# First edge stage of a two-layer graph network: four attribute sums by node as one matmul of 128 x 416

### What does this kernel compute?

```python
h = relu(layernorm(x))
h_s, h_v = lin(h)                        # 64 scalars, 32 x 3 vector components a node
w = silu(edge_scalars @ fc_w1 / 8) @ fc_w2 / 8        # 224 weights an edge
w1, w2, w3, w4, w5 = split(w, [64, 128, 160, 192])
es, ev = h_s[src], h_v[src];  e0, e1 = edge_attr[:, :1], edge_attr[:, 1:4]
m_s1 = w1 * es * e0
m_s2 = w4 * einsum('eci,ei->ec', ev, e1) / sqrt(3)
m_v1 = (w2 * es)[:, :, None] * e1[:, None, :]
m_v2 = w3[:, :, None] * ev * e0[:, :, None]
m_v3 = w5[:, :, None] * cross(ev, e1) / sqrt(2)
agg = segment_sum(concat(m...), dst)     # then linear maps, gates, residual, second layer
```

### What does the change do?

The sixteen products of a group (four attributes x four tiles, each 32 weight columns by the 160 product columns that this attribute needs) become four, one a tile: all 128 columns of `ST` by all 416 columns of `PR`. `PR` has 13 blocks of 32 columns and not 14, in another order, and VectorE makes them in three operations for two tiles instead of six. `pS`, the carry and `W` have 416 columns and not 160; a row of T is 4 x 416 with the attributes in the order 1, 2, 3, 0, of which 1248 columns in the middle are cleared and read. Products of blocks and attributes that no message needs are now summed and stored too.

```diff
-ATTR = 5 * V
-TROW = 4 * ATTR
-PRODUCTS = 14 * V
-TAKEN = ((9, 1), (2, 1), (0, 2), (0, 1))
+SPAN = 13 * V
+TROW = 4 * SPAN
+UNUSED = 5 * V
+USED = 3 * SPAN + 5 * V - UNUSED
+PRODUCTS = 13 * V
+ORDER = (1, 2, 3, 0)
+W3, W1, W4, W2, W5 = 0, 3, 5, 8, 10
...
 def edge_products(nc, out, w, g):
...
-    mult(out[:, :, 9 * V:11 * V], w[:, :, 0:S], g[:, :, 0:S])
-    mult(out[:, :, 2 * V:6 * V].rearrange("p n (h z c) -> p n h z c", h=2, z=2)[:, :, :, 0, :], comps(w[:, :, S:2 * S]), comps(g[:, :, 0:S]))
-    mult(comps(out[:, :, 11 * V:14 * V]), weight(0, 3), v)
-    mult(rows[:, :, :, 0, :], weight(2, 3), v)
-    mult(rows[:, :, 1:3, 2, :], weight(1, 2), v[:, :, 0:2, :])
-    return mult(rows[:, :, 0, 1, :], w[:, :, 2 * S + V:2 * S + 2 * V], v[:, :, 2, :])
+    mult(spread(out, V * W1, (tile(out), n), (5 * V, 2), (1, S)), spread(w, 0, (tile(w), n), (S, 2), (1, S)),
+         spread(g, 0, (tile(g), n), (0, 2), (1, S)))
+    for t in range(n):
+        last = mult(spread(out[:, t, :], 0, (5 * V, 3), (V, 3), (1, V)), spread(w[:, t, :], 2 * S, (V, 3), (0, 3), (1, V)),
+                    spread(g[:, t, :], S, (0, 3), (V, 3), (1, V)))
+    return last
...
-                pool.dma_start(table[:, b:b + 4, :], zero[:, 0:4 * TROW].rearrange("p (b d) -> p b d", b=4)).then_inc(cleared, 16)
+                pool.dma_start(table[:, b:b + 4, UNUSED:UNUSED + USED], zero[:, 0:4 * USED].rearrange("p (b d) -> p b d", b=4)).then_inc(cleared, 16)
...
-        pS = [pb(f"e1_pS{k}", [P, ATTR]) for k in range(2)]
+        pS = [pb(f"e1_pS{k}", [P, SPAN]) for k in range(2)]
...
-                    for c in range(4):
-                        last = nc.tensor.matmul(pS[g][WIN * c:WIN * c + WIN, :], ST[:, 2 * k + g, t, c, :],
-                                                taken(pr, c),
-                                                start=(t == 0), stop=False, skip_group_check=True)
+                    last = nc.tensor.matmul(pS[g][:, :], ST[:, 2 * k + g, t, :, :].rearrange("p c j -> p (c j)"), pr,
+                                            start=(t == 0), stop=False, skip_group_check=True)
...
-                    sp.dma_start(TT[:, u, :], t_rows[:, bass.ds(i * NSUB + u, 1), :].rearrange("p o d -> p (o d)")).then_inc(t_in[u], 16)
+                    sp.dma_start(TT[:, u, :], t_rows[:, bass.ds(i * NSUB + u, 1), UNUSED:UNUSED + USED].rearrange("p o d -> p (o d)")).then_inc(t_in[u], 16)
```

More of the change, by code:

```diff
@@ L29 @@
 EPAD = HALVES * HT * P
-ATTR = 5 * V
-TROW = 4 * ATTR
-PRODUCTS = 14 * V
-TAKEN = ((9, 1), (2, 1), (0, 2), (0, 1))
[L37 to L43, removed]
+SPAN = 13 * V
[5 more added lines that the diff above has]
+W3, W1, W4, W2, W5 = 0, 3, 5, 8, 10
 def column(c, block):
-    start, step = TAKEN[c]
-    return ATTR * c + V * ((block - start) // step)
+    r = ORDER.index(c)
+    return SPAN * r + V * block - UNUSED
 YROW = 5 * D
@@ L85, in blocks, with spread @@
                    ap=[lanes, [step * unit, count], [unit, size]])
+def spread(ap, first, *dims):
+    lanes, (unit, _) = ap.ap[0], ap.ap[-1]
+    return bass.AP(tensor=ap.tensor, offset=ap.offset + first * unit, ap=[lanes] + [[step * unit, count] for step, count in dims])
 def edge_products(nc, out, w, g):
     n = out.shape[1]
[L91 to L94, removed]
     mult = lambda o, a, b: nc.vector.tensor_tensor(o, a, b, ALU.mult)
-    mult(out[:, :, 9 * V:11 * V], w[:, :, 0:S], g[:, :, 0:S])
-    mult(out[:, :, 2 * V:6 * V].rearrange("p n (h z c) -> p n h z c", h=2, z=2)[:, :, :, 0, :], comps(w[:, :, S:2 * S]), comps(g[:, :, 0:S]))
-    mult(comps(out[:, :, 11 * V:14 * V]), weight(0, 3), v)
-    mult(rows[:, :, :, 0, :], weight(2, 3), v)
-    mult(rows[:, :, 1:3, 2, :], weight(1, 2), v[:, :, 0:2, :])
-    return mult(rows[:, :, 0, 1, :], w[:, :, 2 * S + V:2 * S + 2 * V], v[:, :, 2, :])
+    tile = lambda ap: ap.ap[1][0] // ap.ap[-1][0]
+    mult(spread(out, V * W1, (tile(out), n), (5 * V, 2), (1, S)), spread(w, 0, (tile(w), n), (S, 2), (1, S)),
[4 more added lines that the diff above has]
+    return last
 def phase_sems(nc, ctx, prefix=""):
@@ L176, in input_nodes @@
         wv = sb("n1_wv", [96, 192])
-        zero = sb("n1_zero", [P, 4 * TROW])
+        zero = sb("n1_zero", [P, 4 * USED])
         pT = [ctx.enter_context(nc.psum_tensor(f"n1_pT{k}", [P, 2, P], FP32)) for k in range(2)]
@@ L222, in _ @@
                 pool.wait_ge(h_ready, b // 8 + 1)
-                pool.dma_start(table[:, b:b + 4, :], zero[:, 0:4 * TROW].rearrange("p (b d) -> p b d", b=4)).then_inc(cleared, 16)
+                pool.dma_start(table[:, b:b + 4, UNUSED:UNUSED + USED], zero[:, 0:4 * USED].rearrange("p (b d) -> p b d", b=4)).then_inc(cleared, 16)
                 n += 1
             rest = ROWS // P % 4
-            pool.dma_start(table[:, ROWS // P - rest:ROWS // P, :],
-                           zero[:, 0:rest * TROW].rearrange("p (b d) -> p b d", b=rest)).then_inc(cleared, 16)
+            pool.dma_start(table[:, ROWS // P - rest:ROWS // P, UNUSED:UNUSED + USED],
+                           zero[:, 0:rest * USED].rearrange("p (b d) -> p b d", b=rest)).then_inc(cleared, 16)
             pool.dma_start(scratch["H0"][NPAD:ROWS, :], zero[:, 0:D]).then_inc(cleared, 16)
@@ L435, in messages_by_window @@
         PR = sb("e1_pr", [P, HT, PRODUCTS])
-        W = sb("e1_w", [P, 2, ATTR])
+        W = sb("e1_w", [P, 2, SPAN])
         nodes = sb("e1_nodes", [P, WIN])
@@ L482, in half @@
                 sp.dma_start(attr[:, k, :, :].rearrange("p t c -> p (t c)"),
-                             io["attr_col"][bass.ds(h, 1), :, :].rearrange("h p t -> (h p) t")).then_inc(attr_in[k], 16)
+                             io["attr_win"][bass.ds(h, 1), :, :].rearrange("h p t -> (h p) t")).then_inc(attr_in[k], 16)
                 sp.dma_start(delta[:, k, :], scratch["delta"][:, bass.ds(2 * h, 2)]).then_inc(delta_in[k], 16)
@@ L702, in middle_nodes @@
         ident = sb("n2_ident", [P, P])
-        TT = sb("n2_t", [P, NSUB, TROW])
+        TT = sb("n2_t", [P, NSUB, USED])
         AG = sb("n2_ag", [P, 2, 480])
@@ L809, in aggregates @@
                 wait_from(act, turned, before(i, u))
-                nc.scalar.activation(AG[:, k, 0:S], TT[:, u, 0:S], ACT.Copy)
+                row = TT[:, u, :]
+                nc.scalar.activation(AG[:, k, 0:S], row[:, column(0, W1):column(0, W1) + S], ACT.Copy)
                 for x in range(3):
-                    first, step = column(1 + x, W2[0]), column(1 + x, W2[1]) - column(1 + x, W2[0])
-                    nc.scalar.activation(blocks(AG[:, k, :], 96 + P * x, V, 2, V), blocks(TT[:, u, :], first, step, 2, V), ACT.Copy)
-                nc.scalar.activation(blocks(AG[:, k, :], 160, 128, 3, V), blocks(TT[:, u, :], S, V, 3, V),
+                    first = column(1 + x, W2)
+                    nc.scalar.activation(AG[:, k, 96 + P * x:96 + P * x + S], row[:, first:first + S], ACT.Copy)
+                nc.scalar.activation(blocks(AG[:, k, :], 160, 128, 3, V), blocks(row, column(0, W3), V, 3, V),
                                      ACT.Copy).then_inc(copied, 1)
@@ L929, in combine @@
                 part = lambda c, block: row[:, column(c, block):column(c, block) + V]
-                nc.vector.tensor_tensor(AG[:, k, S:96], part(1, W4[0]), part(2, W4[1]), ALU.add).then_inc(dot_ready, 1)
+                nc.vector.tensor_tensor(AG[:, k, S:96], part(1, W4), part(2, W4 + 1), ALU.add).then_inc(dot_ready, 1)
                 for x in range(3):
                     y, z = (x + 1) % 3, (x + 2) % 3
-                    nc.vector.tensor_tensor(AG[:, k, 192 + P * x:224 + P * x], part(1 + z, W5[y]), part(1 + y, W5[z]), ALU.subtract)
+                    nc.vector.tensor_tensor(AG[:, k, 192 + P * x:224 + P * x], part(1 + z, W5 + y), part(1 + y, W5 + z), ALU.subtract)
                 dve.wait_ge(dot_ready, i * NSUB + u + 1)
-                last = nc.vector.tensor_tensor(AG[:, k, S:96], AG[:, k, S:96], part(3, W4[2]), ALU.add)
+                last = nc.vector.tensor_tensor(AG[:, k, S:96], AG[:, k, S:96], part(3, W4 + 2), ALU.add)
                 last.then_inc(combined, 1)
@@ L1584, in general_edges @@
         pW = ctx.enter_context(nc.psum_tensor(f"{tag}_pW", [P, 224], FP32))
-        pS = ctx.enter_context(nc.psum_tensor(f"{tag}_pS", [P, 2, 512], FP32))
+        pS = ctx.enter_context(nc.psum_tensor(f"{tag}_pS", [P, 4, 512], FP32))
         pF = ctx.enter_context(nc.psum_tensor(f"{tag}_pF", [P, 8], FP32))
@@ L1662, in half @@
                     else:
-                        nc.scalar.activation(W[:, :].rearrange("p (b d) -> p b d", b=2), pS[:, :, 0:2 * ATTR], ACT.Copy).then_inc(sum_ready, 1)
+                        nc.scalar.activation(W[:, :].rearrange("p (c d) -> p c d", c=4), pS[:, :, 0:SPAN], ACT.Copy).then_inc(sum_ready, 1)
             general(act, lambda: iterate(act, HALVES, half))
@@ L1689, in half @@
                     else:
-                        for c in range(4):
```

(6 more changed lines are left out.)

### What does the profiler show before the change?

One profiled execution on the slowest core, in us unless ns is written; L12 is line 12 of the kernel. 1 busy time (PEld: TensorE's weight loads), 2 busy tenths in 40 slices (PEclk: granted clock), 3 DMA queues, 4 the chain that ended last, 5 costly groups with the idle time before them and its releaser, 6 DMA issues. The chain is left out here.

```text
span 7656.7 us, 104276 instructions
## 1 busy us (share of the span) xinstructions
PE 4959.2 (65%) x26714; PEld 3107.6 (41%) x26714; DVE 3471.2 (45%) x10031; ACT 982.4 (13%) x2167; POOL 4954.5 (65%) x3605
## 2 busy tenths in 40 slices
PE   5577777777777777777555555454555554348888
PEld 3233333333333333355445444454444544312222
DVE  5344544445444455554222222232223222258998
ACT  1000000000000000043111111111111111110000
POOL 0455555555555555502888888888888888739998
PEclk9878888888788887866666777766666667669999
DMA  3233333333333333345878877877877787678886
GB/s 146 73 81 83 81 81 83 80 82 81 81 83 82 82 82 82 82 144 159 158 157 157 158 156 156 158 154 156 157 158 155 156 158 154 131 268 271 286 282 229
DMA packets 797069, 1065.32 MB, mean 139 GB/s; under 512 B 238536, under 2 KB 602010, under 8 KB 794636
## 3 DMA queue, kind: packets, MB, share of 16 engines
q1 hardware_dynamic: 428868, 745.71, 32.6%
q0 software_dynamic: 313808, 281.85, 23.9%
q10 hardware_dynamic: 54338, 37.12, 1.6%
HBM read 819.33 MB, written 244.92 MB: 139 GB/s over the span
## 5 line engine op out<-in xcount | busy, mean ns | idle before, releaser
L1115 POOL DMA_INDIRECT r_table<-e_sum,e_rows x1616 | 2554.1, 1581 | 549.8 <-issue 367.2
L522 POOL DMA_INDIRECT e_g<-h_table,e_src x1616 | 1608.1, 995 | 1427.0 <-DVE e_pr L95 963.8
L1157 PE MATMUL e_pM<-e_yw,e_oh 128*128 128x160 f32 x3232 | 877.3, 442 | 1480.8 <-DVE e_oh L1186 1440.6
L95 DVE TENSOR_TENSOR e_pr<-e_pW,e_g 128x128 f32<-128x128 f32 (+1 forms) x4848 | 1052.3, 293 | 1503.9 <-remote 1342.7
L613 PE MATMUL e_pS<-e_pr,e_st 128*32 128x160 f32 x12928 | 1040.1, 339 | 729.0 <-issue 726.4
L1157 PEld LDWEIGHTS e_pM<-e_yw,e_oh 128*128 128x128 f32 x3232 | 745.4, 293 | 1591.0 <-DVE e_oh L1186 1432.7
L613 PEld LDWEIGHTS e_pS<-e_pr,e_st 128*32 128x32 f32 x12928 | 527.3, 118 | 1361.5 <-issue 1330.3
L1199 DVE TENSOR_TENSOR e_cand<-e_sum,e_limit 128x32 f32<-128x32 f32 x404 | 78.2, 193 | 1994.8 <-ACT e_sum L1144 1959.8
L601 PE MATMUL e_pW<-e_fc,e_hid 128*128 128x448 f32 x1616 | 815.7, 634 | 7.1 <-issue 7.1
L1167 PE MATMUL e_pE<-e_ms,e_same 128*128 128x168 f32 x3232 | 804.2, 415 | 4.7 <-ACT e_ms L1135 4.7
L1167 PEld LDWEIGHTS e_pE<-e_ms,e_same 128*128 128x128 f32 x3232 | 762.1, 284 | 5.0 <-ACT e_ms L1135 5.0
(11 more groups left out here) (167 smaller groups left out, 4089.9 us busy)
## 6 DMA issues: line engine op xcount, KB each, us to landing
e_rel<-rel_row SPq DMA_DIRECT2D x202, 512.0 KB
e_srow<-in_src_row SPq DMA_DIRECT2D x202, 512.0 KB
e_attr<-in_attr_row SPq DMA_DIRECT2D x202, 500.0 KB
u_rep<-x_table SPq DMA_DIRECT2D x112, 672.0 KB
u_rep<-a_table SPq DMA_DIRECT2D x112, 672.0 KB
e_es<-in_es SPq DMA_DIRECT2D x202, 256.0 KB
u_rep<-x_table SPq DMA_DIRECT2D x112, 448.0 KB
t_table<-e_w ACTq DMA_DIRECT2D x404, 80.0 KB
```

Source lines behind the costliest of these rows:

```text
L95: mult = lambda o, a, b: nc.vector.tensor_tensor(o, a, b, ALU.mult)
L522: nc.gpsimd.indirect_dma_start(G[:, 2 * k + g, t, :], None, scratch["H0"], bass.IndirectOffsetOnAxis(ap=src[:, k, tile:tile + 1], axis=0)) ...
L1115: nc.gpsimd.indirect_dma_start(scratch["R"][m % 5 if m < 15 else 5], bass.IndirectOffsetOnAxis(ap=rows[:, 2 * k + g, t:t + 1], axis=0), SU ...
L1157: last = nc.tensor.matmul(pM[g][:, t // 2, D * (t % 2):D * (t % 2) + D], OH[:, g, P * t:P * t + P], YW[:, k, g, :], start=True, stop=True)
```

### How long did it take before?

| what | value |
|---|---|
| time, median of 3 (lowest to highest) | 6698.22 us (6687.18 to 6709.45) |
| profiled execution, its span | 7656.7 us |
| PE busy | 4959.2 us (65%), 26714 instructions |
| PEld busy | 3107.6 us (41%) |
| DVE busy | 3471.2 us (45%) |
| ACT busy | 982.4 us (13%) |
| POOL busy | 4954.5 us (65%) |
| mean granted TensorE clock | 0.773 |

### What was expected?

The prediction took TensorE to bound the first edge stage after the change: 404 x 5.6 = 2262 us, some 190 us above before, plus perhaps 10 to 20 us for wider rows of T, giving 6900 us, range 6690 to 7080.

### Did it help?

The kernel now needs 8.7% more time.

| | median (lowest to highest) |
|---|---|
| kernel with the change | 7274.21 us (7271.97 to 7277.83) |
| kernel before, same session | 6692.7 us (6673.4 to 6709.45) |
| ratio | 1.0869, 95% interval 1.0841 to 1.0898 |

The change costs about 581 us. The profiled execution took 7270.2 us, as long as the timed ones, so its rows can be read as they stand, unlike those of before.

A forecast was written before the change was run, and what follows sets the result against it.

The forecast's parts named there:

- the direction: Whole kernel: predicted slower, chance 0.75, at 6900 us; faster 0.18, within 0.3% 0.07.
- the wider rows of T: Clearing and reading of T: some 15 MB more for each, perhaps 10 to 20 us.
- TensorE overtakes the gathers and sets the pace: First edge stage after the change: 404 groups at 5.6 us of TensorE work, 2262 us, some 190 us above before.
- TensorE's new pace: First edge stage: sums 2.97 us, 1.7 more; carry about 0.86 us, 0.3 more; an estimated 5.6 us a group.
- The pace before: First edge stage before the change: paced by GpSimd's gathers, 1616 in 2066 us, about 5.1 us a group.
- the long waits for issue: TensorE in the first edge stage before: 2057 us in 2683 waits, most taken to belong to the profiled execution only.
- VectorE and the side terms: VectorE's product operations go from twelve, 2.6 us, to six, off the path; clearing and reading T adds 10 to 20 us.
- The rival, faster through fewer instructions: First edge stage: if issue waits are real in timed runs, about 150 us shorter, to 6550 us; faster 0.18.

### Why the direction was right and the size wrong

**The main cause is the store of a window to T, which grew from 80 to 208 KB.** In the changed kernel the stores and evictions, one behind the other, set the pace of the first edge stage, at 6.5 us a group. Each store must wait for the one before, as windows overlap, and with two buffers the eviction of the next window stands in the same chain. The prediction did not have this chain at all: it counted the wider rows of T where they are cleared and read, some 30 MB for 10 to 20 us, and left out the 404 stores, whose queue went from 37.12 to 90.07 MB. With the wide store put alone into the kernel before, with its small products kept, the kernel took 7237.74 us against 6691.02, a ratio of 1.0822 (1.0755 to 1.0890); with the store of the changed kernel cut back to 80 KB it took 6809.55, 1.0183 (1.0117 to 1.0249). So of the 581 us only about 119 remain without the longer stores, and the stores alone bring 547. The two do not add up, since only the slower of the two paces counts: 5.41 us a group for TensorE, about 6.4 for the chain of stores. The direction was right in part for the reason given: TensorE's longer sums alone make the kernel slower, but by about 119 of the 581 us. The rest came from a chain that the prediction did not have, so for that part the right direction was luck.

**The step that failed: "TensorE overtakes the gathers and sets the pace".** The prediction took the stage after the change as 404 groups of 5.6 us, all TensorE's work. TensorE does overtake the gathers, but it does not set the pace: the chain of stores does, at 6.5 us a group, and the sum put the 404 stores at nothing. The signs stood in the trace of before: where the kernel ran freely, the eviction already waited for the store. This is ScalarE there, in the timeline of 2000 to 2026 us:

```profile
2002.56 1.04 ACTq L557 DMA_DIRECT2D t_table<-e_w  x1
...
2005.62 0.30 ACT L550 ACTIVATE e_w<-e_pS 128x160 f32<-128x160 f32 x1 [3.75 <-DMA t_table<-e_w]
...
2006.61 1.04 ACTq L557 DMA_DIRECT2D t_table<-e_w  x1
```

3.06 us from an issue to the eviction that the landing released and 0.99 to the next issue: 4.05 us a group for 80 KB, close under the 5.1 of the gathers. In other places of that trace the first stretch was as short as 2.71 us. In the changed kernel the two stretches were 5.51 and 1.03 us on average, which is the 6.5 us a group. The last store to T was issued at 2873.5 us, and at 2295.5 in the kernel before with four window buffers, which takes as long as the kernel before: 578 us, nearly the whole loss. A chain that is 1 us under the pace has to be priced whenever a change touches its links; here it touched two, the store by 2.6 times the bytes and the eviction from 0.30 to 0.52 us.

**TensorE's new pace: right in kind, a little high.** Predicted were 5.6 us a group; in the changed kernel with the store cut back to 80 KB the trace showed TensorE busy for 1200 of 1200 us at a granted clock of 1.00, and 5.41 us a group. The prediction added up whole rows, but blocks of passes start under the ends of those before: in that kernel the sums took 2.96 us in their row and 2.80 from their start to that of the carry (2004.99 to 2007.79 us), against 1.22 in the kernel before (2002.43 to 2003.65), 1.6 us more and not 1.7. Another 0.1 us came back between the start of the weight products and that of the sums, 1.60 us before and 1.50 then. So TensorE alone is worth about 119 us, wider clearing and reading of T included, and not 190. Dropping the column blocks cost this time: 32 passes of 160 columns, one after the other at 0.85 ns a column, are an estimated 4.35 us, and they took 1.29. The Trainium skill, "TensorEngine Tiling (Array Packing)", section "Theoretical Speedup", gives up to 4 times for a dimension of 32; by that estimate the rows here show 3.4, which agrees.

**The pace before: right.** The prediction took the long waits for issue (time in which TensorE waited for nothing that the profile shows, 2057 us) as a thing of that one profiled execution, and the gathers as the pace, at 5.1 us a group. A profile of the kernel before with only four window buffers, which left the time unchanged at 6681.3 us, shows the same small products within 2055 us, 231 us of waits for issue in place of 2057, and gathers that wait only 16.2 us for products, 1.252 us each or 5.0 a group. Why the one profile was stretched is not settled; the number of instructions alone does not do it, since this profile has as many.

**VectorE and the side terms.** Half as many product operations took 2.21 and not 2.60 us a group, off the path as said. Clearing was free: the first products start at 233.3 us before and after. The middle stage, from the last store to T to the first scatter of the second edge stage, was 317 us before and 343 after, but 304 to 346 us in the other kernels here with wide rows of T, so the 10 to 20 us of the prediction can't be told apart.

**The rival, faster through fewer instructions, did not show:** in the profile of the kernel before with four window buffers, which took as long as the timed executions, such waits were 231 us and not 2057, and the gathers set the pace there, not TensorE.

**What the chain is made of.** Four window buffers in the changed kernel, which take the eviction out of the chain of stores and leave every byte, gave 6915.62 us, 1.0354 (1.0275 to 1.0433): 359 of the 581 us are gone once the eviction and its hand-overs no longer stand in the chain behind the longer store. Stores alone then follow each other at 5.69 us and not 6.5.

### What carries over to other kernels?

A change that swaps many small products for a few that also compute blocks that no one needs pays for those blocks at each later station: eviction, carry, store. Price every serial chain that the wider result passes, also one that is off the path before, by the rows of its links: issue to landing, landing to eviction, eviction to next issue. And where stores must follow one another, keep the eviction off that chain by more buffers before growing the store.

### What was not expected of the hardware?

In the rows above a store of 80 KB took 3.06 us from issue to the release of the next eviction; one of 208 KB took 5.51 on average, in as many packets (54338 in all for either kernel). The growth of over 2 us for 128 KB looks like far more than the queue's own work: 4.4% of 16 engines over 7270.2 us are 12.7 engine-us a store, and 1.6% over 7656.7 us are 4.9 before; shared among 16 engines that would be 0.8 and 0.3 us.

But the traces' records of single packets show far fewer than 16 at work at once. Each store is 128 data packets, of 640 B before and 1664 B after, and most often four of them are in flight at the same time: 3.65 on average before, 3.43 after. From the first packet's start to the last one's end go 1.15 us before and 3.46 after (medians of nearly 400 stores each), so about 2.3 us of growth lie in the packets themselves. A packet of 640 B took 35 ns on average, one of 1664 B 97 (median 69), so some packets were held up. What held them up, why four are in flight, and whether a store laid out to have more packets in flight would land sooner, was not tried and stays open.

The Trainium skill, "DMA: Bandwidth & Descriptors", section "Anatomy of one DMA", fits a transfer as about 2.0 us and 436 KB a us, for GpSimd's path; an estimate by it is 0.3 us of growth. The stores here go by ScalarE's queue, which that fit does not claim to cover, and they grew by over 2 us.
